# Another queue for the projection weights, and a new order of the first scalings

## The edit

The load of the projection weights `wqkv_s` moves from SyncE's queue, where it stood fifth, to ScalarE's queue behind the positions. In SyncE's queue the identity and the second gain's matrix `tw2` now go ahead of the `x` of batches 2 and 3. The gain and the scaling of batch 0 move up in VectorE's list to stand between the last steps of the angles, the scaling in two halves with a semaphore count for each, which the projection of batch 0 waits for one by one. Batch 1 is scaled by GpSimd. The small reduction `pick` moves from ahead of the first rotation to behind the second. The first two sines wait for twelve steps of the angles and not for all thirteen. The sums of squares of batch 0 and the first gain's products write 64 columns and not 128.

```diff
@@ sync
             load_x(1, toks(1))
-            sp.dma_start(wqkv_s[:, :, :], wqkv.rearrange("(k p) n -> p k n", p=P)).then_inc(ld_wqkv, 16)
-            load_x(2, toks(2, 2))
             sp.dma_start(ident[:, :], consts[:, C_IDENT:C_IDENT + P]).then_inc(ld_ident, 16)
             sp.dma_start(tw2_s[:, :, :], tw2.rearrange("(k p) n -> p k n", p=P)).then_inc(ld_tw2, 16)
+            load_x(2, toks(2, 2))
@@ tensor
-            def scales(tw, ld, dst, done, ms=range(KT)):
+            def scales(tw, ld, dst, done, w):
...
-                        mm = pe.matmul(dst[:, m * S:(m + 1) * S], tw[:, k, m * P:(m + 1) * P],
-                                       small[:, C_COND + k * B:C_COND + (k + 1) * B].unsqueeze(1).to_broadcast([P, S // B, B]),
+                        mm = pe.matmul(dst[:, m * S:m * S + w], tw[:, k, m * P:(m + 1) * P],
+                                       small[:, C_COND + k * B:C_COND + (k + 1) * B].unsqueeze(1).to_broadcast([P, w // B, B]),
@@ first_squares
-                        mm = pe.matmul(ss1_cols(n)[:, i, :], square[:, k, toks(b)], ones[:, 0:S // 2 if n == 2 else S],
+                        w = S // 2 if n in (0, 2) else S
+                        mm = pe.matmul(ss1_cols(n)[:, i, 0:w], square[:, k, toks(b)], ones[:, 0:w],
@@ project
-                if b < 2:
-                    pe.wait_ge(norm_ready, b + 1)
-                elif b < 4:
+                if b == 1:
+                    pe.wait_ge(norm1_ready, 1)
+                elif 2 <= b < 4:
                     pe.wait_ge(norm_late_ready, b // 2)
...
                 for k in ks:
+                    if b == 0:
+                        pe.wait_ge(norm0_ready, k + 1)
@@ tensor, the order
-            scales(tw1_s, ld_tw1, v_bank, scale1_done)
+            scales(tw1_s, ld_tw1, v_bank, scale1_done, S // 2)
...
-            scales(tw2_s, ld_tw2, v_bank, scale2_done)
+            scales(tw2_s, ld_tw2, v_bank, scale2_done, S)
@@ scalar
             act_e.dma_start(pos_i[:, :], pos).then_inc(ld_pos, 16)
+            act_e.dma_start(wqkv_s[:, :, :], wqkv.rearrange("(k p) n -> p k n", p=P)).then_inc(ld_wqkv, 16)
...
-            act_e.wait_ge(tab_step, TAB_STEPS)
+            act_e.wait_ge(tab_step, TAB_STEPS - 1)
             nc.scalar.activation(trig[:, :, 0, :], wrap[:, 0, :, :], ACT.Sin, scale=-1.0).then_inc(trig_ready, 1)
             nc.scalar.activation(trig[:, :, 1, :], wrap[:, 0, :, :], ACT.Sin).then_inc(trig_ready, 1)
+            act_e.wait_ge(tab_step, TAB_STEPS)
@@ vector
-            def scale_x(b):
-                dve.wait_ge(ld_x[b], 16)
-                dve.wait_ge(gain1_ready, KT)
-                ve.tensor_tensor(norm[:, :, toks(b)], x[:, :, toks(b)], gain1[:, :, b:b + 1].to_broadcast([P, KT, S]),
-                                 ALU.mult).then_inc(norm_ready, 1)
+            def scale_x0(k):
+                dve.wait_ge(ld_x[0], 16)
+                dve.wait_ge(gain1_ready, k + 1)
+                ve.tensor_tensor(norm[:, k, toks(0)], x[:, k, toks(0)], gain1[:, k, 0:1].to_broadcast([P, S]),
+                                 ALU.mult).then_inc(norm0_ready, 1)
...
             take_turns(1.0)
+            gain(v_bank, C_LN1, gain1, scale1_done, 1, gain1_ready)
+            scale_x0(0)
             ve.tensor_scalar(wrap[:, 0, :, :], angle[:, :, :], PI_LOW, -PI_LOW, ALU.min, ALU.max).then_inc(tab_step, 1)
+            scale_x0(1)
             ve.scalar_tensor_tensor(out=wrap[:, 1, :, :], in0=angle[:, :, :], scalar=-1.0, in1=angle[:, :, :],
                                     op0=ALU.mult, op1=ALU.max).then_inc(tab_step, 1)
-            gain(v_bank, C_LN1, gain1, scale1_done, 1, gain1_ready)
-            scale_x(0)
-            scale_x(1)
             scale_turn(0)
+            rotate(0)
+            scale_turn(1)
+            rotate(1)
             dve.wait_ge(ld_ident, 16)
             ve.tensor_reduce(pick[:, :], ident[:, :].rearrange("p (j q g) -> p g j q", j=RG, g=KT)[:, :, :, 0:2],
                              AX.XY, ALU.max).then_inc(pick_ready, 1)
-            rotate(0)
-            scale_turn(1)
-            rotate(1)
             gain(v_bank, C_LN2, gain2, scale2_done, 1, gain2_ready)
@@ gpsimd
+            pool.wait_ge(ld_x[1], 16)
             pool.wait_ge(gain1_ready, KT)
+            gp.tensor_tensor(norm[:, :, toks(1)], x[:, :, toks(1)], gain1[:, :, 1:2].to_broadcast([P, KT, S]), ALU.mult).then_inc(norm1_ready, 1)
             scale_x(1)
```

More of the change, by code:

```diff
@@ L149, in block_program @@
         turn_ready = sem("turn_ready")
-        norm_ready, norm_late_ready = sem("norm_ready"), sem("norm_late_ready")
+        norm0_ready, norm1_ready, norm_late_ready = sem("norm0_ready"), sem("norm1_ready"), sem("norm_late_ready")
         qkv_done, sin_ready, cos_ready = sem("qkv_done"), sem("sin_ready"), sem("cos_ready")
@@ L247, in warm_up @@
                     pe.matmul(r_banks[:, 3, 0:P], ones[:, :], ones[:, :], start=True, stop=True)
-            def scales(tw, ld, dst, done, ms=range(KT)):
+            def scales(tw, ld, dst, done, w):
                 pe.wait_ge(ld, 16)
-                for m in ms:
+                for m in range(KT):
                     for k in range(KT):
-                        mm = pe.matmul(dst[:, m * S:(m + 1) * S], tw[:, k, m * P:(m + 1) * P],
-                                       small[:, C_COND + k * B:C_COND + (k + 1) * B].unsqueeze(1).to_broadcast([P, S // B, B]),
+                        mm = pe.matmul(dst[:, m * S:m * S + w], tw[:, k, m * P:(m + 1) * P],
+                                       small[:, C_COND + k * B:C_COND + (k + 1) * B].unsqueeze(1).to_broadcast([P, w // B, B]),
                                        start=k == 0, stop=k == KT - 1)
```

## The program it belongs to

```python
def ada_rms(x, t, w, tw):
    n = x * rsqrt(mean(square(x), -1) + EPS)
    scale = t @ tw.T
    return n * (w * (1.0 + scale))[:, None, :]
h = ada_rms(x, time_emb, ln1_w, ln1_tw)
q, k, v = heads(h @ Wq.T), heads(h @ Wk.T), heads(h @ Wv.T)   # 8, 1 and 1 heads of 32
q, k = apply_rope(q, pos_ids), apply_rope(k, pos_ids)         # sin, cos of pos * freq
attn = softmax(q @ k.T / sqrt(32))
x = x + (attn @ v) @ Wo.T
h = ada_rms(x, time_emb, ln2_w, ln2_tw)
return x + (silu(h @ Wg.T) * (h @ Wu.T)) @ Wd.T               # inner width 1024
```

## The kernel as it stood

| what | before |
|---|---|
| median of three runs | 122.33 us |
| profiled execution, own time | 121.9 us |
| its span | 120.1 us |
| PE busy | 114.8 us (96%) |
| DVE busy | 76.1 us (63%) |
| ACT busy | 58.6 us (49%) |
| POOL busy | 48.8 us (41%) |
| loads and stores in the queue q1 | 6.44 MB |
| granted TensorE clock | 1.0 over the span |

### Its profile

One profiled execution on the slowest core, in us unless ns is written; L12 is line 12 of the kernel. 1 busy time (PEld: TensorE's weight loads), 2 busy tenths in 40 slices (PEclk: granted clock), 3 DMA queues, 4 the chain that ended last, 5 costly groups with the idle time before them and its releaser, 6 DMA issues.

```text
span 120.1 us, 2246 instructions
## 1 busy us (share of the span) xinstructions
PE 114.8 (96%) x830; PEld 89.9 (75%) x830; DVE 76.1 (63%) x158; ACT 58.6 (49%) x114; POOL 48.8 (41%) x69
## 2 busy tenths in 40 slices
PE   6979999999999999999999999999999999999990
PEld 6957686777778655788888888888888888888880
DVE  1869976878975739399920794866476265246381
ACT  4497585887777878994041468742101101110100
POOL 1016768796676881999999900000000000000000
PEclk9999999999999999999999999999999999999999
DMA  2899991000000000000000000000004000000004
GB/s 64 235 287 380 393 384 64 0 5 0 3 5 0 5 0 3 0 0 5 0 0 0 0 0 0 0 0 0 5 0 175 0 0 0 3 0 0 0 5 175
DMA packets 5211, 6.59 MB, mean 55 GB/s; under 512 B 720, under 2 KB 3152, under 8 KB 5200
## 3 DMA queue, kind: packets, MB, share of 16 engines
q1 hardware_dynamic: 5056, 6.44, 15.9%
q10 hardware_dynamic: 144, 0.00, 0.1%
HBM read 5.40 MB, written 1.05 MB: 54 GB/s over the span
## 4 chain that ended last, share of the span: by engine, by line
PE 87%; DMA 4%; issue 2%; ACT 1%; SPq 1%; DVE 1%; POOL 0%
PE r_banks L235 12%; PE r_banks L234 12%; PE r_banks L236 12%; PE x_bank L234 7%; PE x_bank L235 7%; PE x_bank L236 7%; PE r_banks L316 4%; PE x_bank L288 4%; DMA wqkv_s<-in_wqkv 4%; PE x_bank L357 3%; PE y_bank L299 2%; PE r_banks L331 2%; PE v_bank L357 2%; PE y_bank L323 1%; DVE top L745 1%
## 5 line engine op out<-in xcount | busy, mean ns | idle before, releaser
L781 DVE TENSOR_TENSOR act<-r_banks,gate 128x512 f32<-128x512 f32 x16 | 11.0, 689 | 25.0 <-PE r_banks L236 22.1
L598 ACT ACTIVATE gate<-r_banks 128x512 f32<-128x512 f32 x16 | 9.3, 595 | 29.9 <-PE r_banks L236 27.1
L235 PE MATMUL r_banks<-h_l,w_h 128*128 128x512 f32 x60 | 23.8, 397 | 0.0
L234 PE MATMUL r_banks<-h_h,w_h 128*128 128x512 f32 x60 | 23.7, 396 | 0.0
L236 PE MATMUL r_banks<-h_h,w_l 128*128 128x512 f32 x60 | 23.6, 393 | 0.0
L897 POOL TENSOR_TENSOR w_l<-w_s,w_h 128x512 fp32r<-128x512 f32 x12 | 16.5, 1399 | 2.6 <-DVE h_l L772 2.6
L785 DVE TENSOR_TENSOR act_l<-act,act_h 128x512 fp32r<-128x512 f32 x16 | 13.5, 841 | 0.5
L236 PEld LDWEIGHTS r_banks<-h_h,w_l 128*128 128x128 f32 x60 | 11.3, 188 | 2.8
L234 PEld LDWEIGHTS r_banks<-h_h,w_h 128*128 128x128 f32 x60 | 11.3, 188 | 2.8
L235 PEld LDWEIGHTS r_banks<-h_l,w_h 128*128 128x128 f32 x60 | 11.3, 188 | 2.6
L745 DVE TENSOR_REDUCE top<-r_banks 128x4 f32<-128x512 f32 (+1 forms) x15 | 10.2, 720 | 2.3 <-issue 1.5
(11 more groups left out here) (162 smaller groups left out, 217.6 us busy)
## 6 DMA issues: line engine op xcount, KB each, us to landing
w_s<-in_weights SPq DMA_DIRECT2D x13, 256.0 KB, 6.2
x<-in_x_t SPq DMA_DIRECT2D x3, 256.0 KB, 5.3
out_t<-x SPq DMA_DIRECT2D x3, 256.0 KB, 2.1
tw_s<-in_tw SPq DMA_DIRECT2D x2, 256.0 KB, 4.0
wqkv_s<-in_wqkv SPq DMA_DIRECT2D x1, 320.0 KB, 4.8
x<-in_x_t SPq DMA_DIRECT2D x2, 128.0 KB, 2.7
out_t<-x SPq DMA_DIRECT2D x2, 128.0 KB, 2.0
ident<-in_consts SPq DMA_DIRECT2D x1, 64.0 KB, 4.9
```

The costliest lines, as they stand in the source:

```text
L234: pe.matmul(dst, wh, xh, start=first, stop=False)
L235: pe.matmul(dst, wh, xl, start=False, stop=False)
L598: nc.scalar.activation(gate[:, n % 2, :], r_banks[:, n % 2, :], ACT.Silu).then_inc(g_free, 1)
L781: ve.tensor_tensor(act[:, n % 2, :], r_banks[:, 2 + n % 2, :], gate[:, n % 2, :], ALU.mult).then_inc(u_free, 1)
```

## Forecast, written ahead of the run

It took the first rotation, waiting for the sines, to bound the start: 0.45 us gained, about 0.3 us left after the pick, likeliest net 0.2 to 0.3 us after the loads; 122.1 us predicted, range 121.4 to 122.9 us.

## Measured

Change in run time: +1.6%.

| kernel | runs | lowest | median | highest |
|---|---|---|---|---|
| before | 4 | 122.08 us | 122.32 us | 122.94 us |
| after | 4 | 123.57 us | 124.28 us | 125.01 us |

The ratio after to before is 1.0162, 95% interval 1.0124 to 1.0200: slower by 1.6%. The profiled execution took 123.57 us, with a span of 121.6 us, against 121.9 and 120.1 us. It is the fastest of the four, so what follows accounts for 1.67 us and not for the 1.96 us between the medians.

What follows compares the result with a forecast made beforehand.

Steps and rivals of the forecast that it cites:

- TensorE begins the projections near 6.9 us: Start of the kernel: with the weights' load issued about 1.5 us earlier and the gain ahead of the wraps, 0.6 us sooner.
- The first rotation waits for the sines and can start near 8.4 us, a gain of 0.45 us: First rotation: last sine ends at 8.01 us, its multiply at 8.32 us, neither shortened; start near 8.4 instead of 8.85 us.
- The shared DMA engines take most of 0.3 us back, since `x` and the gain's matrix land a few tenths later: First loads: 320 KB brought forward share the engines; if others land tenths later, most of the 0.3 us gain is gone.
- In the worst case the two land 1 us late, the rotation starts near 9.3 us and the kernel takes 123.0 us: First loads, strongest way to the other side: x and gain's matrix 1 us late, gain and sines follow; 123.0 us.
- Behind the start the pipeline is unchanged, so a difference is carried to the end: After the first ten microseconds: pipeline order unchanged, so 0.3 us is carried to the end, less what the loads take back.
- The pick's 0.17 us: VectorE between first rotation and batch 0's maxima: the pick, 0.17 us, now stands there instead of in a wait, leaving about 0.3 us.

## Afterwards

### Why the prediction was wrong

The main cause of the slowdown is that the load of the projection weights starts too early. Issued at 1.16 us by ScalarE's queue and not at 2.66 us behind others, its 320 KB go through the DMA engines together with the first `x` and the first gain's matrix, on which everything at the start depends. With the loads put back in their old order and the rest of the change kept, the kernel took 122.58 us and not 124.28. With nothing but that load moved in the old kernel, it took 124.55 us against 122.03. With the load left in ScalarE's queue but issued at 2.40 us, the first square of `x` started at 3.32 us in the profile, as in the old kernel. The five of its ten runs that the ratio counts were 0.6% faster than before (0.9940, 0.9892 to 0.9988); the median of all ten was 122.98 us. So the loads explain why it is slow; a kernel that is faster in every run was not found.

Step by step:

- *TensorE begins the projections near 6.9 us.* They began at 8.13 us, since the gain's matrix came late. With the load issued at 2.40 us they began at 6.69 us, so the step was right for the order of the work and missed the loads.
- *The first rotation waits for the sines and can start near 8.4 us, a gain of 0.45 us.* It started at 10.64 us, against 8.85 before. With the load issued at 2.40 us it started at 8.38 us in a profiled execution of 120.99 us: the dependency was read rightly, and where the first loads come in time the gain is there.
- *The shared DMA engines take most of 0.3 us back, since `x` and the gain's matrix land a few tenths later.* This is the step that failed, by its size. The first square came 1.50 us later (4.82 against 3.32), and the gain's matrix landed at 6.04 us, where its products had started at 4.83 us before. The prediction took the tenths as the likeliest case from the microsecond from 4 to 5 us, with the DMA engines 89% busy. But the first `x` was in place by 3.32 us; what it met stood in the two microseconds ahead of that row, where the engines moved 71 and 202 GB/s after the change and 169 and 261 GB/s before.
- *In the worst case the two land 1 us late, the rotation starts near 9.3 us and the kernel takes 123.0 us.* That was the mechanism that happened, put down as the unlikely side and with too small a price: the rotation started at 10.64 us and the kernel took 124.28 us. The sum had the delay of the loads alone, and of that the sines felt 1.03 us, as it said. Missing were three terms of 1.29 us together: 0.37 us by which the wrap, a step of the angles that now stands behind the gain and was held up by GpSimd's new multiply (0.67 us for 0.23), put off the sines; 0.50 us on the scaled turns, held up by GpSimd's next one (0.71 us for 0.21); and 0.42 us of waiting for TensorE at half clock.
- *Behind the start the pipeline is unchanged, so a difference is carried to the end.* Nearly: the first scores came 2.10 us late, those from the fourth batch on 1.79 us.
- *The narrowed products* (64 columns and not 128 in the sums of squares of batch 0 and the first gain's products) did not appear in the sum at all. They save no time of their own: the eight products of the gain took 1.09 us with 64 columns after the change and 1.06 us with 128 before. But they widen the spread of the runs. Alone in the old kernel they moved the median from 122.20 to 122.95 us and the highest of twelve runs to 124.92 us. With the loads in their old order and everything else new, ten runs took 121.23 to 124.94 us, and with the products 128 columns wide again twelve runs took 121.52 to 122.59 us. That TensorE then stays at its lower clock through the first projections is seen in the profile of the old kernel with the products narrowed (the first eight projection products took 3.31 us and not 2.40); the slowest executions were not profiled. The spread with the load issued at 2.40 us looks the same, but was not tried with wide products.
- *The pick's 0.17 us* now stands between the second rotation and the maxima, as foreseen, and is small beside the rest.

The clock is at most the second cause. In the profiled execution after, TensorE had no work for 0.95 us ahead of the first sums of squares, and its granted clock was 0.50, that is 1.2 GHz, from 8 to 10 us; the projections took 3.89 us and not 2.40. With two more warm-up products the clock held, the projections took 2.58 us, and the kernel still took 123.78 us, slower than before by 1.3% (1.0133, 1.0077 to 1.0189). "TensorE: Matmul & The Clock Gate" of the Trainium skill, section "What's actually happening", says that the throttled state is the default and activity releases it; the traces agree, as the eight products of the gain, 128 columns each, took 1.06 us in the kernel before, where the clock had come up by then, and 1.92 us with only the load moved, where it had not.

That the two loads slow each other is shown by the traces: from 2 to 3 us the DMA engines moved 71 GB/s with both queues started, against 169 GB/s before, and 202 against 261 GB/s in the next microsecond. The four profiles with the early load show 71 to 96 GB/s from 2 to 3 us, the seven others 130 to 169 GB/s. The engines were not full meanwhile: they were busy for 0.49 and 0.60 of these two microseconds, against 0.68 and 0.85 before. The Trainium skill's page "DMA: Bandwidth & Descriptors", section "Issuing engines are not separate DMA queues", says that loads from all issuing engines run on the same 16 DMA engines and interleave, so that a second issuer saves issue time only. The trace agrees: from 3 to 4 us SyncE's queue moved 0.06 MB and ScalarE's 0.14 MB, where SyncE's had moved 0.26 MB before. By the start of the first square, SyncE's queue had moved 0.27 MB (0.23 MB before) and ScalarE's 0.33 MB besides (before, only the 4 KB of the positions), for a load that is not used before 8.13 us. Why both together moved less in the first microseconds was not tried.

That GpSimd holds VectorE up is shown as well. With no GpSimd work beside them the wrap took 0.22 us and the scaled turns 0.21 us; with it 0.67 and 0.71 to 1.09 us, ending within 0.1 us of GpSimd's multiply. "SBUF — State Buffer" of the Trainium skill, section "Who interferes with whom", has a lock on a port pair that VectorE and GpSimd share, held for a whole instruction; these ends agree with it. What the hold-up costs the kernel in time stays open: the run without it (123.06 us) had TensorE at half clock in its profile, and its ratio to before is that of the same kernel with the GpSimd work (0.9982 against 0.9986).

Also open is whether the load at 2.40 us together with wide products would be steadily faster than before. It was not tried.

### What to carry to other kernels

A load that is needed later should not start beside the loads that everything waits for, even when its issue is free in another queue; hold it behind a semaphore that fires when those are under way, and look that the wait does not hold up a table load. Products at the start that seem wasted, such as 128 columns of which one is read, are not always worth cutting: here the narrower ones took no less time, and the cost, TensorE at its lower clock, showed in some executions and not in others, so judge such a cut by many runs. A small VectorE step beside a long GpSimd multiply must be priced at what is left of the multiply.

### What was not expected of the hardware

- The column of the granted clock stood at 1.00 where the products ran at half speed: with only the load moved, eight products of 128 columns took 1.92 us from 6.15 us on, against 1.06 us in the kernel before. In these traces the column shows a fall (0.50 from 8 to 10 us after the change) but not a clock that has not yet risen, so products of one shape have to be compared.
- A load written behind a table load in ScalarE's list was issued at 1.21 us, beside the table load at 1.18 us. A semaphore wait between the two was needed to delay it, and a wait ahead of both delayed the table load to 3.04 us.
- From the third to the fourth batch's scores it took 4.04 us in the kernel before and 3.74 us after. VectorE had idled 1.15 us before the maxima in between, with no releaser shown, against 0.75 us after. This gave 0.3 us back in every kernel with the new order, and not with the old one (4.05 us with only the load moved, and with only the products narrowed). Its cause was not settled.
